# First batch's shift and scale rows from a broadcast product; weight split and modulation steps re-ordered

## What was changed

Layer 0's modulated input of batch 0 no longer reads rows from DRAM. The conditioning column of batch 0 is copied along 128 columns (`c_first`), so one product of two matmuls gives its shift and scale rows on all 128 partitions, in a bank of its own. The gate row still goes by DRAM. ScalarE instead of VectorE copies the modulation products out of PSUM. VectorE's modulation steps of layer 0 stand behind the second normalisation of batch 0, those of layer 1 later (place 13.5 instead of 0.5). Parting the hidden weights gets places in the lists (3 on ScalarE, 1.5 on GpSimd, counted from batch 0's transposes). The loads of the hidden, output and shared weights are issued ahead of the store of the rows. Some semaphores are merged (`q_scaled` and `q_made` into `q_step`, and so on), with the same waits.

```diff
 PLAN_A = dict(
-    rows_l1=0.5, rows_turn=22, n_low=-0.1, unit=7.0, stretch=1.87, after=72.0, last=55.2, last_gap=2.4, turn=68.2,
+    rows_first=-24, rows_l0=-1,
+    parts_high=3, parts_low=1.5,
+    rows_l1=13.5, rows_turn=22, n_low=-0.1, unit=7.0, stretch=1.87, after=72.0, last=55.2, last_gap=2.4, turn=68.2,
     x_in=31.3, rows_in=48.6, rates=37.1, stats1=27.2, norm1=22.6, stats2=14, norm2=6.6, q_mul=7.1, q_add=9.2,
     sim=15.3, sim_max=14.7, sim_exp=16.5, gated=23, wo=26.4, wo_add=26.2, f_stats=29.8, f_rstd=36.7, f_norm=34.7,
     f_turn=38, fT=39.4, router=40, r_sig=40.9, route=41.3, shared=37.1, s1_act=24.6, s_mul=41.6, rank=43.2,
...
+            c_first = s_act[:, 1, 0:KD * P].rearrange("p (k n) -> p k n", k=KD)
...
-            MOD_STEPS = 3 + 2 + 2 * 6
+            MOD_STEPS = 2 + 2 * 6
+
+            FIRST_ROWS = 2
...
-                store_rows(0)
-
-                sp.wait_ge(mod_stored.sem, 16)
-                sp.dma_start(rowsA[0][:, :, :], mod_rows[0, 0, 0:3].partition_broadcast(P)).then_inc(rowsA_in.sem(0), 16)
-                sp.dma_start(gate_rows[0][:, :, :], mod_rows[0, 0, GB:GB + 1].partition_broadcast(P)).then_inc(rowsA_in.sem(0), 16)
                 sp.dma_start(w_hid[:, :, :], k_tiles(ins["L0_attn_W_hidden"])).then_inc(hid_weights_in.sem, 16)
                 sp.dma_start(b_hid[:, :], ins["L0_attn_b_hidden"]).then_inc(hid_weights_in.sem, 16)
                 sp.dma_start(w_o[:, :, :], k_tiles(ins["L0_attn_W_out"])).then_inc(wo_weights_in.sem, 16)
...
                 sp.dma_start(w_s2[:, :, :], k_tiles(ins["L0_ffn_sw2"])).then_inc(shared_weights_in.sem, 16)
+                store_rows(0)
+
+                sp.wait_ge(mod_stored.sem, 16)
+                sp.dma_start(rowsA[0][:, GA:GA + 1, :], mod_rows[0, 0, GA:GA + 1].partition_broadcast(P)).then_inc(rowsA_in.sem(0), 16)
+                sp.dma_start(gate_rows[0][:, :, :], mod_rows[0, 0, GB:GB + 1].partition_broadcast(P)).then_inc(rowsA_in.sem(0), 16)
...
-                pool.wait_ge(hid_weights_in.sem, 2 * 16)
+
+
+            def parts_pool():
+                yield x1_at(0) + PLAN_A["parts_low"]
                 pool.wait_ge(w_hid_split.sem, 1)
                 pool.tensor_tensor(w_hidL[:, :, :], w_hid, w_hidH[:, :, :].bitcast(F32), ALU.subtract).then_inc(w_hid_split.sem, 1)
 
             def setup_scalar():
                 act.wait_ge(*c_in.all(0))
-                act.activation(c_act[:, :, :], c_tok[:, :, :], ACT.Silu).then_inc(c_act_made.sem, 1)
+                act.activation(c_act[:, :, :], c_tok[:, :, :], ACT.Silu).then_inc(c_step.sem, 1)
+                for l in range(2):
+                    for c in range(3):
+                        act.wait_ge(mod_made.sem, 1 + 3 * l + c + 1)
+                        act.activation(rows[:, l, c * 512:(c + 1) * 512], banks[1 + 3 * l + c][0:B, :], ACT.Copy).then_inc(rows_made.sem, 1)
+
+            def parts_scalar():
+                yield x1_at(0) + PLAN_A["parts_high"]
                 act.wait_ge(hid_weights_in.sem, 2 * 16)
                 act.activation(w_hidH[:, :, :], w_hid, ACT.Copy).then_inc(w_hid_split.sem, 1)
 
             def setup_tensor():
                 pe.wait_ge(consts_made.sem, 2)
-                pe.wait_ge(*c_act_made.all(0))
+                pe.wait_ge(*c_step.at(0, 1))
                 for l in range(2):
                     for k in range(KD):
                         o = (l * KD + k) * B
                         i = pe.transpose(banks[0][:, o:o + B], c_act[:, l, k * P:(k + 1) * P], ident[0:B, 0:B])
                 i.then_inc(modT_turned.sem, 1)
-                pe.wait_ge(*cT_made.all(0))
+                pe.wait_ge(*c_step.all(0))
+                pe.wait_ge(*wmod_in[0].all(0))
+                products(banks[7][:, :], lambda k: c_first[:, k, :], lambda k: wmod0[:, k, 0:2 * D], KD).then_inc(mod_made.sem, 1)
                 for l in range(2):
                     pe.wait_ge(*wmod_in[l].all(0))
                     for c in range(3):
@@ -485,7 +502,7 @@
             def rows_tensor():
                 yield x1_at(0) + PLAN_A["rows_turn"]
                 for l in range(2):
-                    pe.wait_ge(mod_step.sem, MOD_STEPS * (l + 1))
+                    pe.wait_ge(mod_step.sem, FIRST_ROWS + MOD_STEPS * (l + 1))
                     bank = banks[6 + l]
                     for j in range(NMOD * KD):
                         i = pe.transpose(bank[:, j * B:(j + 1) * B], rows[:, l, j * P:(j + 1) * P], ident[0:B, 0:B])
@@ -494,19 +511,17 @@
             def setup_vector():
                 dve.wait_ge(modT_turned.sem, 1)
                 dve.tensor_copy(cT[:, :, :, :], banks[0][:, 0:2 * KD * B].rearrange("p (l k b) -> p l k b", l=2, k=KD)
-                                ).then_inc(cT_made.sem, 1)
-                modulation_vector(0)
+                                ).then_inc(c_step.sem, 1)
+                dve.wait_ge(*c_step.at(0, 2))
+                dve.tensor_copy(c_first[:, :, :], cT[:, 0, :, 0:1].broadcast_to([P, KD, P])).then_inc(c_step.sem, 1)
 
             def modulation_vector(l):
-                first = MOD_STEPS * l
-                for c in range(3):
-                    dve.wait_ge(mod_made.sem, 3 * l + c + 1)
-                    dve.tensor_copy(rows[:, l, c * 512:(c + 1) * 512], banks[1 + 3 * l + c][0:B, :]).then_inc(mod_step.sem, 1)
-                dve.wait_ge(mod_step.sem, first + 3)
+                first = FIRST_ROWS + MOD_STEPS * l
+                dve.wait_ge(rows_made.sem, 3 * l + 3)
                 for which in (CA, CB):
                     r = rows[:, l, which * D:(which + 1) * D]
                     dve.tensor_scalar(r, r, 1.0, None, ALU.add).then_inc(mod_step.sem, 1)
-                done = first + 5
+                done = first + 2
                 for which in (GA, GB):
 
                     r, s, m = rows[:, l, which * D:(which + 1) * D], sgn[:, l, :], mag[:, l, :]
@@ -523,6 +538,12 @@
                     done += 6
 
             def rows_vector():
+                yield x1_at(0) + PLAN_A["rows_first"]
+                dve.wait_ge(mod_made.sem, 1)
+                dve.tensor_copy(rowsA[0][:, SA, :], banks[7][:, SA * D:(SA + 1) * D]).then_inc(mod_step.sem, 1)
+                dve.tensor_scalar(rowsA[0][:, CA, :], banks[7][:, CA * D:(CA + 1) * D], 1.0, None, ALU.add).then_inc(mod_step.sem, 1)
+                yield x1_at(0) + PLAN_A["rows_l0"]
+                modulation_vector(0)
                 yield x1_at(0) + PLAN_A["rows_l1"]
...
                 norm_apply(norm1, b, x, xhatA)
                 yield x1 - PLAN_A["norm1"] + 2
                 dve.wait_ge(*norm1.step.all(b))
-                dve.wait_ge(*rowsA_in.all(b))
                 if b:
+                    dve.wait_ge(*rowsA_in.all(b))
                     dve.wait_ge(*hb_made.all(b - 1))
+                else:
+                    dve.wait_ge(mod_step.sem, FIRST_ROWS)
                 dve.tensor_tensor(h_tok[:, :, :], xhatA[:, :, :], row_of(b, CA).broadcast_to([P, TT, D]), ALU.mult
...
+                    if b == 0 and n == 0:
+                        dve.wait_ge(*rowsA_in.all(0))
                     dve.tensor_tensor(hp, hp, row_of(b, GA).broadcast_to([P, 2, D]), ALU.mult).then_inc(wo_gated.sem, 1)
...
+                if b == 0:
+                    pe.wait_ge(rows_made.sem, 3)
...
-            in_order(*first_layer(att_pool, ffn_pool), hastened(front_pool(0)), *(front_pool(b) for b in every[1:]), *(core_pool(b) for b in every),
+            in_order(stretched(parts_pool()), *first_layer(att_pool, ffn_pool), hastened(front_pool(0)), *(front_pool(b) for b in every[1:]), *(core_pool(b) for b in every),
-            in_order(*first_layer(att_scalar, ffn_scalar, experts_scalar), stretched(decay_rates_scalar()),
+            in_order(stretched(parts_scalar()), *first_layer(att_scalar, ffn_scalar, experts_scalar), stretched(decay_rates_scalar()),
```

More of the change, by code:

```diff
@@ L262, in adaln_kernel @@
         c_in, wmod_in = signal("c_in", 32), [signal(f"wmod{l}_in", 16) for l in range(2)]
-        c_act_made, cT_made = signal("c_act_made"), signal("cT_made")
-        mod_made = signal("mod_made")
+        c_step = signal("c_step", 3)
+        mod_made, rows_made = signal("mod_made"), signal("rows_made")
         mod_step, modT_turned, modT_made = signal("mod_step"), signal("modT_turned"), signal("modT_made")
@@ L270, in adaln_kernel @@
         w_in_in = signal("w_in_in", 16)
-        a_log_in, a_exped, a_made = signal("a_log_in"), signal("a_exped"), signal("a_made")
+        a_log_in, a_step = signal("a_log_in"), signal("a_step", 2)
         mlp_scales_in, units_in = signal("mlp_scales_in"), signal("units_in")
@@ L344, in adaln_kernel @@
             qk_done, qk_biased, qk_act = signal("qk_done", TT), signal("qk_biased", TT), signal("qk_act", TT)
-            q_scaled, q_made = signal("q_scaled", TT), signal("q_made", TT)
-            k_scaled, k_made = signal("k_scaled", TT), signal("k_made", TT)
+            q_step, k_step = signal("q_step", 2 * TT), signal("k_step", 2 * TT)
```

(39 more changed lines are left out.)

## The program it belongs to

```python
mod = (_silu(L0_c) @ L0_wmod).reshape(L0_c.shape[0], 6, 1, -1)      # c: (8, 256), wmod: (256, 6 * 256)
sa, ca, ga, sb, cb, gb = (mod[:, 0], ..., mod[:, 5])
ga = (2 * (ga >= 0) - 1) * jnp.maximum(jnp.abs(ga), 0.25)           # gb in the same way
h = _layernorm(x, axis=-1) * (1 + ca) + sa
x = x + ga * _L0_attn_ref(h, ...)      # layernorm, silu(n @ W_qk), silu(n @ W_hidden), q.k over tokens, softmax sum, gate, W_out
h = _layernorm(x, axis=-1) * (1 + cb) + sb
x = x + gb * _L0_ffn_ref(h, ...)       # shared MLP and a router over 8 experts, top 2
# layer 1: its own modulation, a state-space scan (INTER 512, 16 states), and a ternary MLP of width 1024
```

## Where the time went without the edit

| what | value |
|---|---|
| time, median of 3 runs | 2576.57 us (2573.95 to 2578.89) |
| profiled execution, its own time | 2574.13 us |
| profiled execution, span of the records | 2572.4 us |
| mean granted TensorE clock | 0.94 of full speed |
| TensorE matmul busy | 2278.5 us (89%) |
| VectorE busy | 1738.1 us (68%) |
| ScalarE busy | 1373.4 us (53%) |
| GpSimd busy | 1336.6 us (52%) |
| TensorE share of the chain that ended last | 58% |
| TensorE busy, 21 to 47 us | 0.00 us |
| TensorE busy, 260 to 450 us | 181.62 us |

### One profiled run, no edit

How to read it: one execution, slowest core, us unless ns; L and a number is a source line. 1 busy time by engine, 2 the same in 40 slices (tenths; PEclk the granted TensorE clock), 3 DMA queues, 4 the chain that set the end, 5 groups by cost and what they waited for, 6 DMA issues and landing times.

```text
span 2572.4 us, 27213 instructions
## 1 busy us (share of the span) xinstructions
PE 2278.5 (89%) x8580; PEld 1485.1 (58%) x8580; DVE 1738.1 (68%) x2794; ACT 1373.4 (53%) x1816; POOL 1336.6 (52%) x1152
## 2 busy tenths in 40 slices
PE   4798999989999986688998998998998998998978
PEld 1466766667667552245655654654655655665667
DVE  4345455555554559898798798688688689688730
ACT  1243443525435363466766766766766766765622
POOL 2143252332523235566766756666666666657733
PEclk7899999999999997898999998998999998999989
DMA  6145555564445464445645645645545545546623
GB/s 231 33 137 177 178 161 161 168 199 136 141 137 160 159 204 124 125 132 151 173 131 152 172 132 146 167 138 144 164 136 153 168 134 140 163 136 170 187 69 97
DMA packets 253774, 384.79 MB, mean 150 GB/s; under 512 B 19168, under 2 KB 159984, under 8 KB 253632
## 3 DMA queue, kind: packets, MB, share of 16 engines
q1 hardware_dynamic: 223408, 281.33, 38.1%
q0 software_dynamic: 30224, 101.73, 12.8%
HBM read 345.93 MB, written 47.55 MB: 153 GB/s over the span
## 4 chain that ended last, share of the span: by engine, by line
PE 58%; DVE 15%; issue 11%; ACT 8%; POOL 6%; DMA 2%; DVEq 0%; SPq 0%; POOLq 0%; ACTq 0%
PE bank L233 25%; PE bank L239 8%; PE bank L1555 8%; PE bank L240 8%; DVE w_st L1485 3%; DVE bank L1477 3%; POOL d_in L1467 3%; PE bank L1080 2%; DVE cv L1295 1%; PE bank L1757 1%; PE bank L737 1%; PE bank L739 1%; PE bank L738 1%; PE bank L1758 1%; POOL f1L L1633 1%
## 5 line engine op out<-in xcount | busy, mean ns | idle before, releaser
L1467 POOL TENSOR_TENSOR d_in<-u,bc 128x512 f32<-128x512 f32 x512 | 658.8, 1296 | 365.0 <-DMA bc<-bc_rows 293.7
L1477 DVE TENSOR_TENSOR_SCAN bank<-bank,d_in 128x512 f32<-128x512 f32 x512 | 626.0, 1223 | 95.9 <-ACT bank L1533 62.9
L1555 PE MATMUL bank<-w_st,ident 128*128 128x512 f32 x1024 | 538.4, 640 | 85.0 <-DVE w_st L1485 84.8
L1533 ACT ACTIVATE bank<-dt,a_neg 128x512 f32<-128x512 f32 x512 | 348.2, 689 | 436.5 <-DVE w_st L1485 434.9
L1485 DVE TENSOR_TENSOR w_st<-bank,bc 128x512 f32<-128x512 f32 x512 | 345.2, 674 | 124.8 <-PE bank L1555 124.7
L239 PE MATMUL bank<-f1H,w_ring 128*128 128x512 f32 x768 | 357.3, 465 | 50.9 <-ACT raw L1364 21.5
L1555 PEld LDWEIGHTS bank<-w_st,ident 128*128 128x128 f32 x1024 | 196.5, 201 | 301.9 <-DVE w_st L1485 170.4
L240 PE MATMUL bank<-f1L,w_ring 128*128 128x512 f32 x768 | 308.7, 402 | 0.0
L239 PE MATMUL bank<-f0H,w_ring 128*128 128x512 f32 x512 | 230.8, 451 | 3.6 <-POOL f0L L1633 3.6
L1633 POOL TENSOR_TENSOR f0L<-mid,f0H 128x512 fp32r<-128x512 f32 x128 | 170.1, 1330 | 108.8 <-DVE f0H L1661 77.5
L239 PEld LDWEIGHTS bank<-f1H,w_ring 128*128 128x128 f32 x768 | 149.6, 195 | 128.2 <-issue 78.0
(11 more groups left out here) (210 smaller groups left out, 3966.6 us busy)
## 6 DMA issues: line engine op xcount, KB each, us to landing
bc<-bc_rows SPq DMA_DIRECT2D x256, 512.0 KB, 5.1
w_ring<-w_units POOLq DMA_DIRECT2D x160, 512.0 KB, 4.2
w_exp<-L_ffn_ew SPq DMA_DIRECT2D x240, 256.0 KB, 4.5
eo_rows<-eo SPq DMA_DIRECT2D x56, 256.0 KB, 4.2
xs<-xs_rows SPq DMA_DIRECT2D x24, 512.0 KB, 4.2
w_units<-h_T SPq DMA_DIRECT2D x16, 512.0 KB
xA<-L_attn_x SPq DMA_DIRECT2D x8, 512.0 KB, 6.0
x_mid<-xA SPq DMA_DIRECT2D x8, 512.0 KB
```

Of the source, the lines that this page charges most:

```text
L1467: pool.tensor_tensor(d_in[:, nth(b, s) % IN, :], u[:, c, :], rows_tile(b, use)[:, 0, :], ALU.mult).then_inc(in_made.sem, 1)
L1477: dve.tensor_tensor_scan(bank[:, :], bank[:, :], d_in[:, nth(b, s) % IN, :], 0.0, ALU.mult, ALU.add).then_inc(scanned.sem, 1)
L1533: act.activation(state_bank(b, s)[:, :], dt[:, c, :], ACT.Exp, scale=a_neg[:, c, n:n + 1]).then_inc(dA_made.sem, 1)
L1555: pe.matmul(y_bank(c)[:, :], ident[:, :], w_st[:, nth(b, s) % WG, :], start=False, stop=(n == NST - 1)).then_inc(summed.sem, 1)
```

## Measured

The edit saved 0.99% of the run time.

The changed kernel took 2555.05 us (median of 5 runs, 2549.51 to 2559.52) beside 2578.89 us for the kernel before on the same chip (2573.95 to 2583.46). The ratio is 0.9901, with a 95% interval of 0.9886 to 0.9917. On 2578.89 us that is 25.5 us less, between 21.4 and 29.4 (the two medians lie 23.8 us apart). The profiled execution took 2549.51 us, its span is 2547.7 us against 2572.4, and the mean granted clock 0.945 against 0.940.

The account below looks back on a forecast made before the run. The prediction took the lead-in of batch 0 to be bound by a serial chain that TensorE waits on, and the first layer behind it by TensorE; 2576.6 less 25.5 gave 2551 us, with 2545 to 2560 holding 8 times in 10.

Parts of the forecast that it names:

- The tile at about 22 us: Lead-in of batch 0: the normalised tile is ready at about 22, so TensorE's first transposes move from 47.3, 25 us.
- The split out of the way: Hidden products of batch 0: GpSimd's low part of the weights ends near 33, as do query-key products; 25 us against 58.4.
- VectorE's modulation steps against GpSimd's key scaling, taken as cancelling within 3 us: Before query by key: a possibly shorter 4.43 us TensorE wait and steps falling into GpSimd's 9.04 us key scaling cancel, 3 us either way.
- The lead is kept behind the lead-in: After the lead-in: TensorE paces the first layer, 182 us busy of 190, nothing waits for an early load; 25.5 us kept.
- the way to the other side: Remaining 2,500 us: TensorE's granted clock, 0.94 on average, falls one to two hundredths, costing about 28 us, ending at 2579.

## Looking back

### Why the prediction was right

The kernel was forecast at 2551 us (2545 to 2560), and took 2555.05 us. As a difference it was 25.5 us forecast and 25.5 us measured (ratio 0.9901, interval 21.4 to 29.4 us). That the two agree to the decimal is luck: the interval is 8 us wide, the forecast's terms were 25.3 us at the transposes (47.3 less 22) and 25.4 at the hidden products (58.4 less 33), and one step below came out right as a sum while its parts were not as forecast.

**Main cause.** The lead-in of batch 0 was a single row of waits, during which TensorE stood still for 26.5 us. The change shortens all its links together: TensorE's first transposes start at 22.3 us instead of 47.3, and its query by key products at 48.4 instead of 74.6. It isn't one part that brings this. With the rows going by DRAM again and all else changed, the kernel is 0.9989 of before (2576.69 us beside 2582.69); with the split alone back ahead of the normalisation, 0.9979 (2574.56 us, like the next three beside 2580.17); with the loads alone back behind the rows' store, 0.9947 (2564.14 us); with the second modulation's steps alone back early, 0.9928 (2561.11 us). The split moved alone in the kernel before gives 0.9962 (2569.95 us). Undone in this order, the parts put the start of query by key back by 18.3, 16.7, 10.2 and 6.6 us (one trace each), and cost about 23, 20, 12 and 7 us in time (differences of the ratios, each uncertain by 6 to 7 us, so that the last is not clear of noise by itself). Either way they add up to far more than 25.5 us, 52 and 62. The reason is that they guard waits that stand close behind one another: the rows and the split both hold up TensorE's transposes (39.9 and 38.6 us when undone, 22.3 with the change), the loads and the second modulation hold up the hidden products right behind them (42.6 and 38.6 us instead of 32.2, with the transposes at about 22). The one that comes last sets the time. Part of the first 23 us belongs to a pair: with the loads issued ahead of it, the store of the rows takes 7.26 us instead of 2.09.

**The tile at about 22 us: right.** The statistics of x end at 11.4, the row copies start at 11.8, the normalised tile is ready at 21.05, and TensorE, which ends its own modulation products at about 22.3, is then the later of the two. The product added 1.7 us to TensorE's set-up (14.34 us from 8.02, where it was 12.65 us), and about 1 us was forecast. The rows were forecast at about 10 and came at 12.6, since the product ended only shortly before the copies started; this was hidden, because the normalisation's power ended at 12.49.

**The split out of the way: right.** The hidden weights' split was said to end near 33 us together with the query-key products. It ended at 32.2, they at 31.6, and TensorE waited 0.6 us.

**VectorE's modulation steps against GpSimd's key scaling, taken as cancelling within 3 us: the sum held, the mechanism didn't.** The forecast had VectorE freed of the second modulation ahead of the bias additions, and slowing GpSimd's key scaling with it later. TensorE's wait ahead of query by key is 4.7 us against 4.4, so it wasn't shortened. But the steps didn't fall into the key scaling: two of them ran beside GpSimd's key additions (2.61 us for the two), the others from 48.4 us on, beside TensorE. What the wait ends with is GpSimd's last key addition: at 74.48 before, 0.1 us ahead of query by key at 74.58, and at 48.27 after, ahead of 48.38. The profile calls this wait "issue". The timeline of the kernel before, 55 to 75 us, and of the changed kernel, 30 to 50 us, each with VectorE's scaling of the query and GpSimd's key additions:

```profile
59.80 2.48 DVE L612 TENSOR_TENSOR qk_tok<-qk_tok,os_row_t 128x512 f32<-128x512 f32 x4
...
69.54 4.94 POOL L671 TENSOR_TENSOR qk_tok<-qk_tok,os_row_t 128x512 f32<-128x512 f32 x4
```

```profile
32.28 6.83 DVE L635 TENSOR_TENSOR qk_tok<-qk_tok,os_row_t 128x512 f32<-128x512 f32 x4
...
41.92 6.35 POOL L696 TENSOR_TENSOR qk_tok<-qk_tok,os_row_t 128x512 f32<-128x512 f32 x4
```

Before, VectorE's scaling and its additions ran back to back from 59.80 to 64.68, and GpSimd's first product, begun at 60.55, lasted 5.29 us (9.04 us for its four). Now GpSimd's bias addition comes first, from 32.13 to 34.54, since the late split stands ahead of it; VectorE's first multiplication waits beside it (2.82 us), and GpSimd's key scaling starts only at 35.17. From there the two engines take turns: 6.83 us for VectorE's four, 6.79 us for GpSimd's. From the first multiplication to query by key it is 14.8 us before and 16.1 us after, 1.3 us lost.

The place of the second modulation is worth more than the 3 us that the prediction allowed. Put back early, its steps end only at 37.8 us: layer 0's steps now stand behind the second normalisation too (21.0 to 26.2), and GpSimd's subtractions hold three of the second modulation's. TensorE then waits 7.6 us for the bias additions, and query by key comes 6.6 us later. So the two sides did not cancel: with the early place the lead at query by key would have been 19.6 us instead of 26.2, and the stretched scaling took only 1.3 us. That the lead came out near the forecast 25 us with the late place is right in size and not in the reason given.

**The lead is kept behind the lead-in: right, as far as a measurement shows it.** It is 26.2 us at query by key, 24.8 us at the normalised tile of the first feed-forward (109.10 against 84.26), and 24.7 us at the end of the two profiled executions. Of the first loss, 0.9 us is the clock. After the wait of 4.7 us the 32 matmuls of query by key took 16.31 us, where they took 15.40 us after 4.4 us, and the two kernels' granted clock in the stretches around them shows the fall and the return to full speed. First the kernel before, then the changed one (stretch, us, busy and count of PE, PEld, DVE, ACT, POOL, then the granted clock, 0.5 being 1.2 GHz and 1.00 being 2.4 GHz, the share of the DMA engines and GB/s):

```profile
68.00:75.00 7.00, 2.57 (x11) 1.84 (x10) 0.00 (x0) 2.73 (x4) 6.48 (x6) 0.93 0.38 127
75.00:82.00 7.00, 7.00 (x14) 2.92 (x14) 0.84 (x2) 0.78 (x2) 0.00 (x0) 0.82 0.00 0
```

```profile
47.00:54.00 7.00, 5.62 (x8) 2.56 (x9) 5.00 (x14) 0.00 (x0) 1.27 (x2) 0.56 0.10 16
54.00:61.00 7.00, 7.00 (x17) 3.04 (x16) 1.69 (x4) 1.56 (x4) 0.00 (x0) 1.00 0.70 219
```

On the other side, the changed kernel's query-key products ran at full clock, with 7.13 us instead of 8.82: TensorE had just been busy with the modulation and was granted 1.00 between 21 and 32 us, where before it had stood still and was granted 0.53 between 47 and 54 us. The clock over the whole, feared as the way to the other side, was 0.945 after and 0.940 before in the profiled executions, and 0.943 to 0.946 in all five of the changed kernel. It didn't fall, and most of its rise lies in the first 130 us (0.87 against 0.80), where TensorE no longer stands still. That way was also priced too low: one hundredth of 0.94 over 2,500 us is 27 us, so one to two hundredths would have cost 27 to 53 us and not about 28.

Later the leads of single executions wander by several microseconds: in the trace of the changed kernel it is 28.4 us at the first state-space projection (863.3 against 891.7) and 24.7 us at the end. Executions of one kernel differ by 6 to 17 us, so the ratios, with intervals of 4 to 6 us to either side, resolve nothing finer.

### What to carry to other kernels

When an engine stands still in a lead-in, list everything that has to be true before it can start, each with its own time of arrival. A change that removes only the longest one is worth the distance to the next; here each of four, when undone, delayed query by key by 6.6 to 18.3 us with the others in place. Work that isn't needed yet but stands earlier in an in-order list, such as the split ahead of a 1.0 us power, costs its own length and the wait for its input too: here GpSimd waited until 33.19 for the weights and for ScalarE's part of the split, and only then came its own 4.49 us. Moving it is not always free, as in its new place it can hold another engine (4.58 us for a step of 0.28 us).

A small store that has to come back fits badly into a queue with bulk loads. Ahead of them, its wait for its data holds them back (the hidden products came 10.4 us later); behind them, it is slow itself (7.26 us instead of 2.09). Here the way out was to make the result where it is needed: two matmuls with a stationary operand of equal columns replaced the store and the read on the path to the first tile.

### What the runs showed of the hardware

A VectorE instruction on 8 partitions, 0.28 us alone, took 4.58 us when it met GpSimd's 4.54 us subtraction, and ended 0.14 us after it. GpSimd's subtraction was not slowed (4.49 us alone), so this reads as VectorE being held until GpSimd was done. With the modulation steps early in the changed kernel, two such steps took 5.87 us in the same way and ended 0.15 us after the split. The Trainium skill, page "SBUF — State Buffer", section "Who interferes with whom", says that a VectorE instruction in a 2-port mode or with two inputs in SBUF contends with GpSimd for a shared pair of ports, and that the loser is blocked for the whole instruction; the 4.58 us row agrees with the second half, and the row is a tensor-scalar operation, one of the kinds the page names.

Which engine pays depends on which is ahead. In the kernel before, VectorE had eight operations with two inputs in SBUF back to back, 0.6 us apart, and a GpSimd product begun 0.75 us after the first of them lasted 5.29 us, to 1.2 us behind the last of them, where 1.3 us is its length undisturbed. In the changed kernel GpSimd was ahead with a bias addition: VectorE's first multiplication took 2.82 us, and from then on, with such operations waiting on both engines, each took 1.7 to 1.8 us on either side.

The bias additions, which read one operand from PSUM, were not touched by this: 0.69 us each at 28.23 and 29.95 us in the changed kernel, in the middle of GpSimd's 4.52 us split (27.66 to 32.18), and all 32 of their kind took 0.67 to 0.69 us in the kernel before, the first four (57.40 to 59.86) with GpSimd idle. The same section of the Trainium skill's page "SBUF — State Buffer" says that a VectorE instruction with at most one input in SBUF, outside the 2-port modes, doesn't contend with GpSimd; this trace agrees.

A small transfer issued behind bulk loads took longer. The 48 KB store took 2.09 us with the bulk loads held back and 7.26 us behind about 3 MB of them. The issue itself of a 4 KB load (`rbias_row`) took SyncE 3.11 us in the changed kernel, where it took 0.76 us in the kernel before. Whether that is because the queue was full, no run shows.
